# First shared-expert group moved ahead of the expert blocks, attention banks regrouped, probabilities scaled before their transposes

## Chip, cores and metric

One Trainium2 chip, one core. The time is the device time of one execution of the whole program, in microseconds. Three runs of the kernel before gave 2755.38, 2759.39 and 2763.37 us: median 2759.39 us.

## The reference, cut to what matters

```python
def block(x):                                  # [1, 512, 64, 64]
    h = _ln_c(x)                               # per-token LayerNorm over channels
    # 1x1 projection to q, k, v; 3x3 depthwise convolution; rotary embedding of q and k
    attn = einsum('nahwe,nahwkle->nahwkl', q, kg) * scale     # 7 x 7 neighbourhood, 8 heads of 64
    attn = softmax(attn.reshape(..., 49), axis=-1)
    out = einsum('nahwp,nahwpe->nahwe', attn, vg)
    x1 = x + w_out @ out + b_out
    t = _ln_t(x1)                              # 4096 tokens of 512
    shared = einsum(silu(gate(t)) * up(t), shared_w_down) / 2      # 2 shared experts of 256
    top-6 of 64 routed experts of width 256, capacity 768 rows each, gates from the softmax
    return x1 + shared + sparse
```

All arithmetic is float32.

## The kernel before, in words

The program is four stages, each a block in which every engine runs its own hand-written order, with a barrier between them.

`project_and_convolve` (to about 600 us) makes q, k and v. The change leaves it alone.

`attention_and_routing` (about 600 to 1183 us) has 32 tiles T of 128 queries; a tile is 4 units, a unit u is two heads' worth of one window of 196 keys. TensorE (`block.tensor`, L670 to L677) runs step i as `score_heads(i + 2)`, `turn_heads(i)`, `tail(i)`, `value_heads(i - 1)`. VectorE runs `mask_heads(i + 2)` and `tail(i)` (L859 to L862); ScalarE runs `copy_turned(i)`, `tail(i)`, sometimes `tile_queries`, then `exp_heads(i + 2)` (L744 to L752). Scores go to three PSUM banks `ps_s`, one head to a bank; the two transposed probability blocks of a head go through `ps_t` and, copied, through the value product into `ps_o`. ScalarE's exponential (L711) also gives the row sums `total`. Once per tile VectorE takes their reciprocals (L775), GpSimd widens them to 128x512 (`widen`, L914 to L920, two multiplies), TensorE spreads them over the partitions with a product with `K_SAME` (L653) into `ps_x`, and VectorE multiplies the copied output `raw_o` by them into `aoT` (L815).

Token tiles r (128 tokens, 32 of them) follow in the tails: the step `tokens_at(i, k)` is i = 19 + 4r + k. k = 0 is the output projection (L663, PE), k = 1 the residual sum and the statistics (L781 to L785, DVE), k = 2 the normalization (L791), k = 5 the transposes of the normalized tile (L627, PE) and their copy (L734, ACT), k = 6 the router product (L634) and its read (L798), k = 7 the largest eight (L821, L822, DVE) and, waiting for them, two small exponentials on ACT (L738, L739), k = 8 the gates and the choice (L838 to L845), k = 10 the ranks, k = 11 slots (L807, L808) and k = 12 rows (L827 to L833). All of projection, transposes, logits, ranks and the spreading product use the one bank `ps_x`, so each waits for the reader of the one before: L622 makes the transposes of one tile wait until L781 of the next has read the projection. Four residues of i mod 4 thus carry fixed extra work: 3 (projection; rows and gates on DVE), 0 (residual sum; transposes), 1 (router), 2 (slots and the largest eight). `tile_queries` comes four times in 16 units, at i mod 16 = 4, 7, 10, 13, behind the tail of ScalarE's step and ahead of its exponentials. GpSimd also adds the bias (L900), takes powers (L904) and scatters ids (L910).

```python
for i in range(-2, LAST):                      # L744, ScalarE
    if 0 <= i < UNITS:
        copy_turned(i)
    tail(i)
    ...
    if 0 <= i + 2 < UNITS:
        exp_heads(i + 2)
```

`expert_blocks` (to about 2397 us) runs 216 blocks of 128 gathered rows: gather (L1069), transposes on DVE (L1208), up product (L1102), SiLU, product, down product (L1120). It starts with the fetch of the lists of ids (L1074) and of the first weights (L1024), then also loads the shared weights `up` and `down` (L1031).

`shared_and_combine` (to the end) loads the normalized tokens of `tn_d` again, transposes them on TensorE (L1316), copies them (L1357), and for 8 groups of 512 tokens does the shared gate and up products (L1325, L1329: 32 products of 128x128 by 512 a group) and the down products (L1337: 16 a group), two groups pipelined. DVE forms row numbers `place` a group ahead (L1380 to L1387), multiplies the hidden rows (L1395), adds six gathered rows to a tile (L1403, AHEAD = 2 tiles before they are needed) and last the shared output (L1412). GpSimd gathers the rows (L1304).

Of the kernel before, what the change touches and what calls it, by code (L numbers as in the profile page):

```python
# [12 lines left out]
C = 512  # L13
IMG = 64
N = IMG * IMG
P = 128
# [426 lines left out]
def attention_and_routing(nc, x_tok, masks, w_out, b_out, router_w, router_b, q_d, k_d, v_win, x1_d, tn_d, ids_d,  # L443
                          k_sb, gates, experts_of, slots_of, starts, blocks):
# [7 lines left out]
    with ExitStack() as ctx:  # L452
# [14 lines left out]
        inv = [sb(f"inv{s}", [P, NH]) for s in range(2)]  # L467
        inv_wide = [sb(f"inv_wide{s}", [P, CC, SIDE, Q_COLS]) for s in range(2)]
        raw_o = [sb(f"raw_o{s}", [P, C]) for s in range(2)]
# [3 lines left out]
        tnT = sb("tnT", [P, C])  # L473
# [18 lines left out]
        lists_f = sb("lists_f", [1, NB // 32, P // 32, 32])  # L492
# [6 lines left out]
        q_tiled, widened = sem("q_tiled"), sem("widened")  # L499
        strip_in, xt_in, x1_out, tn_out, ids_out = [  # L500
            [sem(f"{n}{s}") for s in range(2)] for n in ("strip_in", "xt_in", "x1_out", "tn_out", "ids_out")]
        v_in = [sem(f"v_in{s}") for s in range(4)]
        w_in, setup, zeroed = sem("w_in"), sem("setup"), sem("zeroed")
        scored, masked, exp_done, turned, turn_copied, value_done, o_copied = [
            sem(n) for n in ("scored", "masked", "exp_done", "turned", "turn_copied", "value_done", "o_copied")]
        inv_done, spread, heads_done, projected, x1_done, var_done, rstd_done, tn_done, tnT_done, tnT_copied = [
            sem(n) for n in ("inv_done", "spread", "heads_done", "projected", "x1_done", "var_done", "rstd_done", "tn_done", "tnT_done", "tnT_copied")]
# [16 lines left out]
        with nc.Block() as block:  # L524
            @block.sync
            def _(sp):
# [23 lines left out]

                load_strip(0)
# [11 lines left out]
                for T in range(NT + 5):  # L563
                    if 0 <= T - 5 < NT:
                        store(T - 5)
                    if 2 <= T - 3 < NT:
                        load_x(T - 3)
                    for n in range(2 * T + 4, 2 * T + 6):
                        if n < 2 * NT:
                            load_values(n)  # L570
                    if T % TILES_A_STRIP == TILES_A_STRIP - 1 and T // TILES_A_STRIP + 2 < STRIPS:
                        load_strip(T // TILES_A_STRIP + 2)
                for s in range(2):
                    sp.wait_ge(x1_out[s], 16 * (NT // 2))
                    sp.wait_ge(tn_out[s], 16 * (NT // 2))
                sp.wait_ge(map_done, 1)

            @block.tensor
            def _(pe):
                ident = k_sb[:, K_ID:K_ID + P]  # L580

                def score_heads(u):
# [3 lines left out]
                    if w == 0 and t == 0:  # L586
                        pe.wait_ge(strip_in[s % 2], 16 * (s // 2 + 1))
                        pe.wait_ge(q_tiled, NH * (s + 1))
                    for a in range(2):
                        m, h = 2 * u + a, 2 * (w % 2) + a  # L590
                        wait(pe, masked, m - 2)
                        nc.tensor.matmul(ps_s[m % 3][:, 0:KEYS].rearrange("p (r c) -> p r c", c=K_COLS), q_tile[s % 2][:, h, t, :],  # L592
                                         k[s % 2][:, h, :, FIRST_COL[t]:FIRST_COL[t] + K_COLS], start=True, stop=True).then_inc(scored, 1)

                def turn_heads(u):
                    pe.wait_ge(exp_done, 2 * u + 2)
# [7 lines left out]
                def value_heads(u):  # L604
                    n, w = divmod(u, 2)
                    pe.wait_ge(turn_copied, u + 1)
                    if w == 0:
                        pe.wait_ge(v_in[n % 4], 16 * (n // 4 + 1))
                        wait(pe, o_copied, 2 * (n - 1))
# [8 lines left out]
                def tail(i):  # L618
                    r = tokens_at(i, 5)
                    if r is not None:  # L620
                        pe.wait_ge(tn_done, r + 1)
                        wait(pe, x1_done, min(r + 2, NT))  # L622
                        wait(pe, logits_read, r)
                        wait(pe, ranks_read, r - 1)
                        for c in range(CC):
                            at = slice(c * P, (c + 1) * P)
                            last = nc.tensor.transpose(ps_x[:, at], tn[r % 2][:, at], ident)  # L627
                        last.then_inc(tnT_done, 1)
                    r = tokens_at(i, 6)
                    if r is not None:  # L630
                        pe.wait_ge(tnT_copied, r + 1)
                        nc.tensor.matmul(ps_x[:, 0:E], ones[0:1, :], rb[:, :], start=True, stop=False)
                        for c in range(CC):
                            last = nc.tensor.matmul(ps_x[:, 0:E], tnT[:, c * P:(c + 1) * P], rw[:, c, :], start=False, stop=c == CC - 1)  # L634
                        last.then_inc(logits_done, 1)
                    r = tokens_at(i, 10)
                    if r is not None:
# [3 lines left out]
                        nc.tensor.matmul(ps_x[:, P:P + E], k_sb[:, K_BEFORE:K_BEFORE + P], taken[:, :], start=True, stop=True)  # L641
                        nc.tensor.matmul(ps_x[:, P + E:P + 2 * E], ones[:, :], taken[:, :], start=True, stop=True).then_inc(ranked, 1)
                    T = tile_at(i, 6)
                    if T is not None:
                        pe.wait_ge(widened, 2 * (T + 1))
                        wait(pe, heads_done, T)
                        if tokens_at(i, 3) is not None:
                            pe.wait_ge(x1_done, tokens_at(i, 3) + 1)
                        if tokens_at(i, 7) is not None:
                            pe.wait_ge(logits_read, tokens_at(i, 7) + 1)  # L650
                        if tokens_at(i, 11) is not None:
                            pe.wait_ge(ranks_read, tokens_at(i, 11) + 1)
                        nc.tensor.matmul(ps_x[:, :], k_sb[:, K_SAME:K_SAME + P], inv_wide[T % 2][:, :, :, :].rearrange("p h r c -> p (h r c)"),  # L653
                                         start=True, stop=True).then_inc(spread, 1)
                    r = tokens_at(i, 0)
                    if r is not None:
                        pe.wait_ge(heads_done, min(TILES_A_STRIP * (r // 4 + 1) + r % 4, NT))
                        if tokens_at(i, 8) is not None:
                            pe.wait_ge(logits_read, tokens_at(i, 8) + 1)
                        if tokens_at(i, 12) is not None:  # L660
                            pe.wait_ge(ranks_read, tokens_at(i, 12) + 1)
# [31 lines left out]
            def _(act):  # L693
# [9 lines left out]
                def exp_heads(u):  # L703
                    T, h = divmod(u, CC)
                    if h == 0:
                        wait(act, inv_done, T - 1)
                    wait(act, turned, u - 3)
                    for a in range(2):
# [3 lines left out]
                                             accum_out=total[T % 2][:, 2 * h + a:2 * h + a + 1]).then_inc(exp_done, 1)  # L712

# [5 lines left out]
                def tail(i):  # L719
                    for half in range(2):  # L720
                        T = tile_at(i, 3 + 2 * half)
                        if T is not None:
                            n = 2 * T + half
                            act.wait_ge(value_done, 2 * (n + 1))
                            wait(act, heads_done, T - 1)
                            for a in range(2):
                                at = slice(a * HD, (a + 1) * HD)
                                nc.scalar.activation(raw_o[T % 2][at, :].rearrange("p (h r i c) -> p h r i c", h=CC, r=SIDE, c=SIDE)[:, :, :, half, :],
                                                     ps_o[n % 2][at, :].rearrange("p (h a r c) -> p h a r c", a=2, r=SIDE, c=SIDE)[:, :, a, :, :], ACT.Copy).then_inc(o_copied, 1)
                    r = tokens_at(i, 5)  # L730
                    if r is not None:
                        act.wait_ge(tnT_done, r + 1)
                        wait(act, logits_done, r)
                        nc.scalar.activation(tnT[:, :], ps_x[:, :], ACT.Copy).then_inc(tnT_copied, 1)  # L734
# [9 lines left out]
                for i in range(-2, LAST):  # L744
# [10 lines left out]
            def _(dve):  # L755
# [3 lines left out]
                def mask_heads(u):  # L759
                    s, t = divmod(u // 2, WINDOWS)  # L760
                    kind = 3 * (0 if s == 0 else 2 if s == STRIPS - 1 else 1) + (0 if t == 0 else 2 if t == WINDOWS - 1 else 1)
                    for a in range(2):
                        m = 2 * u + a
                        dve.wait_ge(scored, m + 1)
                        wait(dve, exp_done, m - 3)
                        settled(dve, passed)
                        nc.vector.tensor_tensor_reduce(score[m % 4][:, :], ps_s[m % 3][:, 0:KEYS], mask[:, kind, :], -SCALE, 3e38, ALU.add, ALU.min,  # L767
                                                       low[:, m % 8:m % 8 + 1]).then_inc(masked, 1)

                def tail(i):  # L770
                    T = tile_at(i, 3)
                    if T is not None:
                        dve.wait_ge(exp_done, 2 * CC * (T + 1))
# [758 lines left out]
```

## Time and profile before

| | |
|---|---|
| median of three runs | 2759.39 us |
| profiled execution, its own time | 2760.99 us |
| its span, first to last instruction | 2759.1 us |
| PE busy | 2487.7 us (90%) |
| DVE / ACT / POOL busy | 1506.1 / 815.5 / 1367.8 us |
| mean granted TensorE clock | 0.955 of 2.4 GHz |
| DMA | 427.08 MB, mean 155 GB/s |

PE is busy nine tenths of the span. Each float32 matmul appears as two records; a record's duration overlaps that of the next, so the pace is read from starts, not from durations.

### The profile page before, as it was taken

Reading aid. Unit: us, or ns where it says so; the run is one execution under the profiler, and the core shown is the slowest. Engines: PE = TensorE matmul, PEld = TensorE weight load, DVE = VectorE, ACT = ScalarE, POOL = GpSimd, SP = SyncE. Lnnn points to the kernel's source line nnn. Section 1 sums busy time; section 2 is a strip of 40 time slices with the busy share of each in tenths; the row PEclk is TensorE's granted clock in tenths of the full one; section 3 lists DMA queues with packets and bytes.
Section 4 is the critical chain, followed back from the end, with each engine's and each line's share of the span. In section 5 each row is a group of like instructions: output and inputs, shape, how many; then the busy total and the mean of one; then the engine's idle time right before and its main releaser. Section 6 shows DMA issues by size and latency. Waiting matters only on the chain. (4 is left out here: it accounts for less than half of the span.)

```text
span 2759.1 us, 34431 instructions
## 1 busy us (share of the span) xinstructions
PE 2487.7 (90%) x8107; PEld 1303.5 (47%) x8108; DVE 1506.1 (55%) x2724; ACT 815.5 (30%) x1966; POOL 1367.8 (50%) x1440
## 2 busy tenths in 40 slices
PE   6589999629999988559999999999999999799999
PEld 3244444227777776324444444444444444344443
DVE  6999899944677777622222222222222222266675
ACT  3333222127565654112222222222222222211110
POOL 4000010001455555666676767666767676376654
PEclk9799999859999999669999999999999999899999
DMA  5066051464454442156855444664455655376665
GB/s 171 4 107 108 14 113 24 91 192 130 135 149 140 141 135 87 39 207 236 318 189 166 165 161 148 221 224 143 165 188 190 207 167 165 119 226 222 223 197 163
DMA packets 189043, 427.08 MB, mean 155 GB/s; under 512 B 38931, under 2 KB 68883, under 8 KB 179220
## 3 DMA queue, kind: packets, MB, share of 16 engines
q1 hardware_dynamic: 108436, 261.65, 31.2%
q0 software_dynamic: 49408, 107.66, 13.2%
q10 hardware_dynamic: 31104, 56.64, 5.5%
q8 instruction: 44, 0.72, 0.1%
q14 instruction: 51, 0.42, 0.1%
HBM read 301.39 MB, written 124.42 MB: 154 GB/s over the span
## 5 line engine op out<-in xcount | busy, mean ns | idle before, releaser
L1069 POOL DMA_INDIRECT xg<-tn_d,quarter x864 | 814.9, 943 | 354.2 <-issue 257.1
L1102 PE MATMUL ps_u<-w,xT 128*128 x1728 | 785.4, 597 | 28.4 <-DVE xT L1208 28.2
L1213 DVE TENSOR_TENSOR h<-sg,ps_u 128x256 f32<-128x256 f32 x216 | 90.9, 421 | 808.0 <-ACT sg L1156 808.0
L1102 PEld LDWEIGHTS ps_u<-w,xT 128*128 128x128 f32 x1728 | 313.2, 191 | 346.4 <-issue 345.9
L388 DVE SCALAR_TENSOR_TENSOR acc<-raw,tp,acc 128x4096 f32<-128x4096 f32 x90 | 403.2, 4487 | 11.3 <-ACT acc L309 8.0
L1120 PE MATMUL ps_y<-w,hT 128*128 x864 | 406.1, 592 | 1.5 <-ACT hT L1151 1.5
L242 PE MATMUL ps_q<-xn,wt 128*128 128x512 f32 x768 | 342.8, 601 | 0.0
L1304 POOL DMA_INDIRECT got<-rows_d,place x192 | 210.0, 1094 | 150.4 <-DVE o L1403 59.8
L1208 DVE STREAM_TRANSPOSE xT<-xg 128x512 f32<-128x512 f32 x216 | 239.4, 1109 | 42.9 <-DMA xg<-tn_d,quarter 24.4
L1120 PEld LDWEIGHTS ps_y<-w,hT 128*128 128x128 f32 x864 | 164.1, 190 | 207.9 <-issue 207.9
L242 PEld LDWEIGHTS ps_q<-xn,wt 128*128 128x128 f32 x768 | 145.5, 194 | 169.4 <-issue 169.1
L1156 ACT ACTIVATE sg<-ps_u 128x256 f32<-128x256 f32 x216 | 82.7, 383 | 470.4 <-PE ps_u L1102 470.4
L910 POOL DMA_INDIRECT ids_d<-token,row_to x192 | 192.1, 1000 | 56.8 <-issue 56.8
L1163 ACT ACTIVATE y<-ps_y 128x512 f32<-128x512 f32 x216 | 129.0, 597 | 293.9 <-PE ps_y L1120 293.9
L440 POOL TENSOR_SCALAR diag<-k_sb,tp 128x128 f32<-128x128 f32 x12 | 21.6, 1809 | 365.1 <-PE ps_l L262 365.1
L614 PEld LDWEIGHTS ps_o<-probT,v 98*128 98x128 f32 x1024 | 130.4, 193 | 29.3 <-issue 26.8
L300 ACT ACTIVATE raw<-ps_q 128x512 f32<-128x512 f32 x96 | 57.3, 600 | 282.9 <-PE ps_q L242 219.1
L767 DVE CUSTOM_DVE_ANT_0 score<-ps_s,mask 128x196 f32<-128x196 f32 x256 | 86.5, 360 | 98.0 <-PE ps_s L592 89.4
L614 PE MATMUL ps_o<-probT,v 98*128 98x128 f32 x1024 | 137.7, 278 | 0.0
L1151 ACT ACTIVATE hT<-ps_h 128x256 f32<-128x256 f32 x216 | 82.8, 383 | 148.1 <-ACT y L1163 137.2
L900 POOL TENSOR_TENSOR xt<-xt,bo_all 128x512 f32<-128x512 f32 x32 | 41.3, 1289 | 169.7 <-DMA ids_d<-zeros 169.5
L663 PE MATMUL ps_x<-wo,aoT 128*128 128x512 f32 x256 | 122.3, 623 | 3.3 <-DVEq L804 2.5
(186 smaller groups left out, 2904.7 us busy)
## 6 DMA issues: line engine op xcount, KB each, us to landing
w<-in_experts SPq DMA_DIRECT2D x64, 1536.0 KB
rows_d<-y ACTq DMA_DIRECT2D x216, 256.0 KB
v<-v_win SPq DMA_DIRECT2D x64, 392.0 KB
v_win<-tmp SPq DMA_DIRECT2D x256, 56.0 KB
k<-k_d SPq DMA_DIRECT2D x8, 1792.0 KB, 12.4
xg<-tn_d,quarter POOLq DMA_INDIRECT x864
rows_d<-zero SPq DMA_DIRECT2D x10, 1024.0 KB
acc<-in_x_tok SPq DMA_DIRECT2D x32, 256.0 KB, 3.5
```

The lines of the kernel that those rows point to most:

```text
L242: last = nc.tensor.matmul(ps_q[n % 4][:, :], wt[i % W_SLOTS_][:, c, :], xn[:, c, n * CH:(n + 1) * CH], start=c == 0, stop=c == CC - 1)
L388: nc.vector.scalar_tensor_tensor(a, raw[i % 2][:, dy:dy + IMG, dx:dx + IMG], tp[:, i, t:t + 1], a, ALU.mult, ALU.add).then_inc(conv_done i ...
L614: last = nc.tensor.matmul(ps_o[n % 2][:, h * P:(h + 1) * P], v[n % 4][0:K_PART, c, h * P:(h + 1) * P], probT[u % 3][0:K_PART, at:at + P], ...
L663: last = nc.tensor.matmul(ps_x[:, :], aoT[r // 4 % 2][:, c, 2 * (r % 4):2 * (r % 4) + 2, :], wo[:, c, :], start=c == 0, stop=c == CC - 1)
L910: nc.gpsimd.indirect_dma_start(out=ids_d, out_offset=bass.IndirectOffsetOnAxis(row_to[r % 2][:, c:c + 1], 0), in_=token[r % 2][:, :], in_o ...
L1069: nc.gpsimd.indirect_dma_start(out=xg[s][:, f, :], out_offset=None, in_=tn_d.rearrange("n (q c) -> (n q) c", q=QS), in_offset=bass.Indirec ...
L1102: last = nc.tensor.matmul(ps_u[s % 2][:, :], xT[s % 2][:, c * P:(c + 1) * P], w[:, bass.ds(slot, 1), c * 2 * F:(c + 1) * 2 * F].rearrange( ...
L1120: last = nc.tensor.matmul(ps_y[i % 2][:, :], hT[i % 2][:, c * P:(c + 1) * P], w[:, bass.ds(slot, 1), UP + c * C:UP + (c + 1) * C].rearrang ...
L1163: nc.scalar.activation(y[i % R][:, :], ps_y[i % 2][:, :], ACT.Copy).then_inc(y_copied, 1)
L1208: nc.vector.transpose(xT[i % 2][:, :].rearrange("p (k b f) -> p f k b", f=QS, b=Q), xg[i % R][:, :, :].rearrange("p f (k a) -> p f k a", a ...
L1213: nc.vector.tensor_tensor(h[s % 2][:, :], sg[s % 2][:, :], ps_u[s % 2][:, F:2 * F], ALU.mult).then_inc(h_done, 1)
L1304: nc.gpsimd.indirect_dma_start(out=got[t % 4][c][:, :], out_offset=None, in_=rows_d, in_offset=bass.IndirectOffsetOnAxis(place[g % 2][:, a ...
```

## The change

In attention, `total` is inverted for each unit (a 128x2 reciprocal on DVE, issued between `mask_heads(i + 2)` and `tail(i)`), and ScalarE multiplies the probabilities of unit i + 1 by it between its own tail and `exp_heads(i + 2)`. The transposes wait for that (`shared_out`). `widen`, the spreading product and the DVE multiply are gone; ScalarE copies the value product straight into `aoT`. The scores of the two heads of a unit share one bank, 256 columns apart, in two banks instead of three; the mask of the first waits for both. The bank so freed is `ps_r`: transposes of normalized tiles, logits and ranks move there from `ps_x`. Each copied transposed tile `tnT` (two buffers now) is also stored to DRAM as `tnT_d`.

Group 0 of the shared expert moves to the start of the expert stage: its 48 products, SiLUs and hidden products run before the first block, its output is copied to `sh`; VectorE's first hidden product precedes its reading of the ids, and the row numbers of two groups (`PLACED = 2`) are formed there. `up` is loaded during attention, the transposed tokens of groups 0, 1 and 2 at the start of the expert stage.

The combine stage loses the reload, the transposes and their copies, and starts at group 1. VectorE's order is `hidden(t)`, row numbers in every fourth turn, `add_rows(t)`, `add_shared(t)`, no longer two tiles ahead.

```diff
-        ps_s = [ps(f"ps_s{b}") for b in range(3)]
+        ps_s = [ps(f"ps_s{b}") for b in range(2)]
...
-        ps_x = ps("ps_x")
+        ps_x, ps_r = ps("ps_x"), ps("ps_r")
+        HALF = CH // 2
...
+                def store_turned(r):
+                    sp.wait_ge(tnT_copied, r + 1)
+                    sp.dma_start(group_of(tnT_d, r * P, P), tnT[r % 2][:, :].rearrange("p (c t) -> p c t", t=P)).then_inc(tnT_out[r % 2], 16)
...
+                    wait(pe, masked, 2 * (u - 1))
                     for a in range(2):
...
                 def turn_heads(u):
-                    pe.wait_ge(exp_done, 2 * u + 2)
+                    pe.wait_ge(shared_out, 2 * u + 2)
...
                         pe.wait_ge(tn_done, r + 1)
-                        wait(pe, x1_done, min(r + 2, NT))
...
-                        nc.tensor.matmul(ps_x[:, :], k_sb[:, K_SAME:K_SAME + P], inv_wide[T % 2][:, :, :, :].rearrange("p h r c -> p (h r c)"),
-                                         start=True, stop=True).then_inc(spread, 1)
...
+                def share_heads(u):
+                    act.wait_ge(inv_done, u + 1)
+                    for a in range(2):
+                        m = 2 * u + a
+                        nc.scalar.activation(prob[m % 8][:, :], prob[m % 8][:, :], ACT.Copy, scale=inv[u % 2][:, a:a + 1]).then_inc(shared_out, 1)
...
+                    if 0 <= i + 1 < UNITS:
+                        share_heads(i + 1)
                     if 0 <= i + 2 < UNITS:
                         exp_heads(i + 2)
...
-                        dve.wait_ge(scored, m + 1)
+                        dve.wait_ge(scored, 2 * u + 2)
...
+                def share_heads(u):
+                    T, h = divmod(u, CC)
+                    dve.wait_ge(exp_done, 2 * u + 2)
+                    wait(dve, shared_out, 2 * (u - 1))
+                    nc.vector.reciprocal(inv[u % 2][:, :], total[T % 2][:, 2 * h:2 * h + 2]).then_inc(inv_done, 1)
...
-                        nc.vector.tensor_tensor(aoT[s % 2][:, :, :, t * Q_COLS:(t + 1) * Q_COLS],
-                                                ps_x[:, :].rearrange("p (h r c) -> p h r c", r=Q_ROWS, c=Q_COLS),
-                                                raw_o[T % 2][:, :].rearrange("p (h r c) -> p h r c", r=Q_ROWS, c=Q_COLS), ALU.mult).then_inc(heads_done, 1)
...
+                sp.dma_start(tnT[0][:, :, :], group_of(tnT_d, 0, CH)).then_inc(first_in, 16)
                 for expert in range(W_SLOTS):
                     wait(sp, w_in, 16 * expert)
                     load(expert)
...
                 def first():
+                    for f in range(SC):
+                        shared_up(f)
+                    for t in range(TILES):
+                        shared_down(t)
                     up(0, 0, expert_of(0), weights(0))
+                    pe.wait_ge(sh_copied, TILES)
...
                 def first():
+                    link(nc.vector.tensor_scalar(spare_row[:, :], k_sb[:, K_P:K_P + 1], float(NB * P), None, ALU.add))
+                    shared_hidden(0)
                     list_rows(0, 0, 1)
                     for i in range(4):
                         quarters(0, i)
+                    shared_hidden(1)
                     list_rows(1, 1, NB // Q)
+                    shared_hidden(2)
                     turn_x(0, 0)
+                    shared_hidden(3)
                     turn_x(0, 1)
+                    for g in range(PLACED):
+                        places(g)
                     gated(0, 0)
                     quarters(1, 0)
...
-                for t in range(TILES):
-                    turn_tokens(t)
-                for g in range(GROUPS + 1):
+                for g in range(1, GROUPS + 1):
...
+                for t in range(NT):
+                    if t < SC * (GROUPS - 1):
+                        hidden(t)
+                    if t % TILES == 1 and PLACED + t // TILES < GROUPS:
+                        places(PLACED + t // TILES)
+                    add_rows(t)
+                    add_shared(t)
```

## Rows read from the trace of the kernel before

**Rows 1.** Busy time by stretch; us, engine busy (count), clock, DMA share, GB/s

```profile
604.00:654.00 50.00, 47.70 (x319) 43.60 (x320) 18.55 (x94) 40.71 (x127) 5.97 (x9) 0.91 0.49 160
654.00:1080.00 426.00, 393.47 (x2398) 312.04 (x2395) 304.57 (x1143) 254.76 (x805) 215.89 (x244) 0.99 0.46 136
...
1097.00:1169.00 72.00, 44.80 (x145) 26.93 (x143) 47.18 (x165) 7.96 (x31) 48.66 (x49) 0.69 0.14 45
...
1183.00:1211.00 28.00, 0.00 (x1) 0.01 (x1) 5.52 (x16) 1.28 (x1) 16.02 (x17) 0.50 0.59 210
...
2408.00:2756.00 348.00, 344.65 (x880) 157.26 (x880) 224.53 (x305) 35.82 (x60) 209.02 (x191) 0.99 0.66 211
```

**Rows 2.** Timeline of PE in attention, 908 to 929 us; start, us, engine, line

```profile
908.66 0.83 PE L592 MATMUL ps_s<-k,q_tile 128*128 128x196 f32 x4
...
909.76 1.02 PE L653 MATMUL ps_x<-inv_wide,k_sb 128*128 128x512 f32 x2
910.62 1.06 PE L614 MATMUL ps_o<-probT,v 98*128 98x128 f32 x8
...
912.18 0.60 PE L601 MATMUL ps_t<-k_sb,prob 128*98 128x128 f32 x4
912.62 3.60 PE L663 MATMUL ps_x<-wo,aoT 128*128 128x512 f32 x8
...
917.62 0.60 PE L601 MATMUL ps_t<-k_sb,prob 128*98 128x128 f32 x4
919.58 0.63 PE L627 MATMUL ps_x<-k_sb,tn 128*128 128x128 f32 x4 [1.37 <-issue]
...
928.79 2.74 PE L663 MATMUL ps_x<-wo,aoT 128*128 128x512 f32 x6
```

**Rows 3.** Timeline of DVE in attention, 909 to 912 us

```profile
909.38 0.36 DVE L767 CUSTOM_DVE_ANT_0 score<-ps_s,mask 128x196 f32<-128x196 f32 x1 [0.87 <-PE ps_s L592]
...
910.00 0.56 DVE L807 TENSOR_TENSOR picked<-chosen,rank 128x384 f32<-128x384 f32 x1
910.59 0.55 DVE L808 TENSOR_REDUCE slots_of<-picked 128x6 f32<-128x384 f32 x1
...
911.78 0.22 DVE L821 MAX8 big<-logit 128x8 f32<-128x64 f32 x1
912.03 0.16 DVE L822 TENSOR_SCALAR nbig<-big 128x1 f32<-128x1 f32 x1
```

**Rows 4.** Timeline of ACT in attention, 912 to 913 us

```profile
912.23 0.35 ACT L738 ACTIVATE expo<-logit,nbig 128x64 f32<-128x64 f32 x1 [1.66 <-DVE nbig L822]
...
912.85 0.44 ACT L711 ACTIVATE prob<-score,low 128x196 f32<-128x196 f32 x1
```

**Rows 5.** Groups by form, 660 to 1080 us; busy, mean ns, idle before

```profile
L717 ACT ACTIVATE probT<-ps_t 98x512 f32<-98x512 f32 x105 | 62.0, 590 | 92.5 <-PE ps_t L601 92.4
...
L700 ACT ACTIVATE q_tile<-q 64x512 f32<-64x512 f32 x48 | 30.0, 625 | 0.9
...
L827 DVE TENSOR_SCALAR fits<-slots_of 128x6 f32<-128x6 f32 x24 | 25.6, 1066 | 0.0
```

**Rows 6.** Timeline of the start of the expert stage, 1188 to 1218 us

```profile
1188.59 21.12 SPq L1024 DMA_DIRECT2D w<-in_experts  x4
...
1211.00 6.62 PE L1102 MATMUL ps_u<-w,xT 128*128 x8 [28.24 <-DVE xT L1208]
```

**Rows 7.** Combine stage: PE timeline, then DVE groups of 2400 to 2760 us

```profile
2402.84 1.11 PE L1316 MATMUL ps_x__0<-k_sb,tn 128*128 128x128 f32 x4 [5.89 <-DMA tn<-tn_d]
...
2558.16 3.60 PE L1325 MATMUL ps_g__1<-tnT,up 128*128 128x512 f32 x8
2561.59 3.60 PE L1329 MATMUL ps_u__1<-tnT,up 128*128 128x512 f32 x8
...
L1403 DVE SCALAR_TENSOR_TENSOR o<-got,gates,o 128x512 f32<-128x512 f32 x160 | 120.3, 752 | 5.7
...
L1380 DVE TENSOR_TENSOR chosen_<-k_sb,experts_of 128x1536 f32<-128x1536 f32 x8 | 14.0, 1752 | 0.0
```

More of the change, by code:

```diff
@@ L472, in attention_and_routing @@
         tn = [sb(f"tn{s}", [P, C]) for s in range(2)]
-        tnT = sb("tnT", [P, C])
+        tnT = [sb(f"tnT{s}", [P, C]) for s in range(2)]
         stats, moments = sb("stats", [P, 6]), sb("moments", [P, 2])
@@ L732, in tail @@
                         act.wait_ge(tnT_done, r + 1)
-                        wait(act, logits_done, r)
-                        nc.scalar.activation(tnT[:, :], ps_x[:, :], ACT.Copy).then_inc(tnT_copied, 1)
+                        wait(act, logits_done, r - 1)
+                        wait(act, tnT_out[r % 2], 16 * (r // 2))
+                        nc.scalar.activation(tnT[r % 2][:, :], ps_r[:, :], ACT.Copy).then_inc(tnT_copied, 1)
                     r = tokens_at(i, 7)
@@ L925, in _ @@
                 add_bias(0)
-                for T in range(TILES_A_STRIP + 1):
-                    widen(T)
                 for r in range(NT + 3):
@@ L975, in pipeline, with expert_blocks @@
     last(last_turn)
-def expert_blocks(nc, experts, tn_d, ids_d, rows_d, k_sb, blocks, shared):
+def expert_blocks(nc, experts, tn_d, tnT_d, ids_d, rows_d, k_sb, blocks, sh_up, sh_down, sh_down_w, tnT, sh, place, PLACED, gates, experts_of, slots_of, starts):
+    TILES = CH // P
     UP, DOWN = CC * 2 * F, FC * C
@@ L1028, in _ @@
                     load(expert)
-                for n, (to, src) in enumerate(shared):
-                    sp.dma_start(to[:, :, :], src).then_inc(shared_in[n], 16)
+                    if expert == 0:
+                        sp.dma_start(sh_down[:, :, :], sh_down_w).then_inc(down_in, 16)
+                sp.dma_start(tnT[1][:, :, :], group_of(tnT_d, CH, CH)).then_inc(groups_in, 16)
+                sp.wait_ge(sh_up_done, SC)
+                sp.dma_start(tnT[0][:, :, :], group_of(tnT_d, 2 * CH, CH)).then_inc(groups_in, 16)
                 last_turn = last_used(sp)
@@ L1057, in _ @@
                 settled(sp, passed)
-                for n in range(len(shared)):
-                    sp.wait_ge(shared_in[n], 16)
+                sp.wait_ge(groups_in, 32)
             @block.gpsimd
@@ L1167, in first @@
                 def first():
+                    for f in range(SC):
+                        act.wait_ge(sh_gate, f + 1)
+                        wait(act, sh_h, f)
+                        nc.scalar.activation(sh_sg[:, :], ps_sg[:, :], ACT.Silu).then_inc(sh_silu, 1)
+                    for t in range(TILES):
+                        act.wait_ge(sh_down_done, t + 1)
+                        nc.scalar.activation(sh[:, t, :], ps_y[t % 2][:, :], ACT.Copy, scale=0.5).then_inc(sh_copied, 1)
                     silu(0, 0)
@@ L1449, in program @@
         blocks = Blocks(sb)
+        up = sb("up", [P, CC, 2 * SH])
         if True:
[L1451 to L1453 removed]
+            attention_and_routing(nc, x_tok, masks, w_out, b_out, router_w, router_b, q_d, k_d, v_win, x1_d, tn_d, tnT_d, ids_d,
+                                  k_sb, gates, experts_of, slots_of, starts, blocks, up, sh_up)
+        down = sb("down", [P, SC, C])
+        tnT = [sb(f"tnT_g{s}", [P, CC, CH]) for s in range(2)]
+        sh = sb("sh", [P, CH // P, C])
+        place = sb("place", [P, NT * TOPK], i32)
+        PLACED = 2
         if True:
[L1455 removed]
+            expert_blocks(nc, experts, tn_d, tnT_d, ids_d, rows_d, k_sb, blocks, up, down, sh_down, tnT, sh, place, PLACED, gates, experts_of, slots_of, starts)
         if True:
[L1457 removed]
+            shared_and_combine(nc, up, down, tnT, sh, place, PLACED, tnT_d, x1_d, rows_d, out, k_sb, gates, experts_of, slots_of, starts)
 def shape_constants():
```

276 lines of the change are left out of this document (122 added, 154 removed).

## The prediction

> **What bounds the kernel now.** I read the busy time by stretch first [rows 1]. PE is busy 394 of 426 us in attention's main phase and 345 of 348 us in the combine stage; the expert blocks between them are PE's too, and the change leaves their pace alone. So what counts is PE's work and PE's idle time. PE does nothing in the 28 us between the routing and the first block. In the first 50 us of attention ACT, at 41 us busy, is close to full.
>
> Then one tile of attention step by step [rows 2]. From projection to projection is 16.17 us (912.62 to 928.79). The transposes L627 start at 919.58, while the turn before them started at 917.62 and takes 0.44 (912.18 to 912.62): 1.5 us are waited, the wait on the residual sum that the shared bank imposes. Nothing else in the tile waits; the work is about 14.7 us. Last, the two seams: the first expert product [rows 6] and the first product of the combine stage [rows 7].
>
> **Attention, part by part.** The spreading product takes PE 0.86 us a tile (909.76 to 910.62, [rows 2]). It goes, and with `ps_r` the wait of 1.5 us goes. PE's work is then 13.85 us a tile.
>
> What is late next is the scaling. In ScalarE's step with i mod 4 = 2 it stands behind the small exponentials of the router, and these behind VectorE's tail. I follow that path from the start of the scores, 908.66. The first mask starts 0.72 later [rows 2, 3]. Now it waits for the second score too, one half of the scores' 0.67 us later: 1.05. Two masks and the rest of their issue take 0.55 to 0.62: 1.60. The reciprocal of 128x2 is not in the trace; it is bounded by nothing and by a mask's 0.36, and I take 0.11, since it is tiny. Slots and reduction take 0.59 each (910.00 to 910.59 to its successor), the largest eight 0.25 to L822 (911.78 to 912.03), and the exponential starts 0.20 after that [rows 3, 4]. The DVE multiply that stood between is gone. Both exponentials take 0.62 (912.23 to 912.85). That is 3.95 us. The two scalings, 128x196 from SBUF to SBUF, are not in the trace: the nearest row is the exponential of the same size, 0.44, and the 128x64 one at 0.35 is a floor. A pair is 0.70 to 0.90; I take 0.85 with the hand-over. The turn may start at 4.80.
>
> PE gets to that turn after 912.18 minus 908.66 less the spreading product, 2.66 us. So PE waits 2.14 us a tile, where before it waited 1.5. The period is 13.85 + 2.14 = 16.0 us against 16.17: 0.2 us less for each of the 25 tiles that have router work, **5 us less**. Bounds from the scaling alone: 0.1 us a tile either way, 3 us.
>
> `tile_queries`, two activations of 0.625 [rows 5], also stands ahead of the scaling. Before, it stood ahead of exponentials needed two steps later and was covered. Its cover goes: at i mod 16 = 10 its 1.25 us add whole to the path above. At i mod 16 = 4 the path is mask, reciprocal and the copies of the turned scores (0.59, L717) and of `tnT`; ScalarE is ready for the next turn some 3.2 us into a step in which PE takes 2.6 us plus the next scores' 0.67. That is level, so 1.2 us comes through. At 13 there is a us of slack and 0.2 comes through, at 7 nothing, under the projection's 3.4. So 2.6 us a strip over six strips: **15 us more**; between 0, if the stalls overlap, and 4 times 1.25 times 6, 30.
>
> The first 19 steps are bounded by ACT. It does per unit 0.59 and two exponentials with their sums, output copies and queries, about 2.1 to 2.4 us; scalings add 0.7. From [rows 1], 45 us for 19 steps, 2.4 each; after, 2.77 each: **7 us more** (0 to 13).
>
> The end of attention (1097 to 1169, [rows 1]) is a chain of DVE, POOL and PE with the clock at 0.69. GpSimd's scatters and bias set the pace, unchanged. The DVE multiply and a few handovers of the bank go: **4 us less** (0 to 8). Stores of `tnT` are 32 of 256 KB on SP's queue, each behind a copy that ends before the tile store next to it, with v loaded four windows ahead and DMA at 0.46: nothing, or up to 5 us if v comes late. Attention in sum: 5 − 15 − 7 + 4, **13 us longer**.
>
> **Shared group 0 ahead of the experts.** A product of 128x128 by 512 takes (2561.59 − 2558.16)/4 = 0.858 us at the full clock [rows 7]. 48 of them are 41.2 us on PE's path before the first block. Their cover is the idle time. SP issues its first load at 1188.59; four expert loads of 1536 KB issue over 21.12 us, 7 us each [rows 6]. The 1 MB of `tnT` alone would be 4.7 us, behind or with the first weights 11.7: PE begins between 1193 and 1200, I take 1197, 14 us before the 1211.0 of now. The slow start, eight records in 6.62 us at a granted clock near half, is merely moved onto the shared products. DVE reads the ids only after its first hidden product; the row gathers then still finish well before PE is through with the 41 us. Two sets of row numbers, three passes of 1.75 us each [rows 7] and little ones, 12 us, lie beside the 13.7 us of down products; without these they would delay the first gate. Block 0 starts 41 − 14 = **27 us later** (22 to 34).
>
> **The combine stage.** PE has 28 up steps of 8 products and 28 down steps of 4: 336 by 0.858 = 288 us. It no longer waits 5.89 us for a load and turns tokens: its first product can start at 2400.5 in the old clock of the span, not at 2408. With 2.5 us for the slow clock, it ends at 2691.5. POOL, 1.09 us busy a gather [rows 1], some 7.5 us a tile, stays under PE's 10.3. VectorE, six adds of 0.75, hidden and shared 0.7 each, is under it as well, at 6 us, 12 with row numbers, which the next turns take up. But at the end DVE is no longer two tiles ahead. After the last up step four tiles of about 5.3 us are left, 22 us with the add before them, against 13.7 of down products; with the store it ends 11 us after PE, at 2703, where it was 2759.1 (3 after PE): **56 us less** (50 to 62).
>
> Sum: 13 + 27 − 56 = **16 us less**. Against the profiled execution's own 2760.99 this is 2745; it stands 1.6 above the median of the runs, 2759.39, so I give 2744.
>
> **A rule against a row.** L827, on 128x6, lasts 1.07 us on average [rows 5], far above its size; GpSimd runs multiplies and bias at that time. The Trainium skill, page SBUF — State Buffer, section "SBUF: two separate sides", says that VectorE in a two-port mode and GpSimd share one port pair as an exclusive lock, held for a whole instruction. By that the row is a wait for GpSimd, with which its 1.07 us agrees, and with the widening multiplies gone it would be shorter: the slower rival below would not come about, and the sum stays 2744.
>
> **Rivals.**
> *Scaling hides (0.12).* If ScalarE's path is shorter than I count, PE is at 13.85 us a tile, 2.3 less than now: 58 us over 25 tiles, plus 4 from the end, less 7 for the start, 55 less instead of 13 more. Total 2676. For it: ACT busy is only 255 of 426 us. Against: the chain above is a chain of waits, not of load.
> *Queries don't show (0.14).* 2744 − 15 = 2729.
> *VectorE late, slower (0.14).* The reciprocal of the step with i mod 4 = 3 waits for ScalarE's exponential, itself behind the late scaling: DVE enters its heaviest tail about 1.6 us later than its mask allows. That tail is 5 us with L827's wait. If it is over 0.3 us longer than now, the mask of the next step, its reciprocal and scaling come after PE wants them, and PE waits a second time. At 1.1 us over (L827's wait once more) it costs 28 us: 2772. It decides from 0.3 us; slower than now from 0.9 us. Against: L827's long mean [rows 5] comes with GpSimd's multiplies beside it, and the change takes the widening away.
> *Cancels (0.12).* The start of the experts costs 34, first steps 13: 2757.
> My forecast itself has 0.48; its own range is 2733 to 2756.
>
> **Chances.** A measurement here tells 0.3%, 8 us, from no change. Faster: 2751 or less, the forecast's larger part (0.36) and both fast rivals, 0.62. Same: 0.22. Slower: 0.16. The range, 2700 to 2776, leaves out the first rival and the ends.
>
> **What would show it.** Wait rows of L601 behind ScalarE's new line, about 2 us once a tile, and none at L627; a period near 16.0, and near 17 to 18.5 where queries fall. The first block's product starting at about 1255 (1211, 13 from attention, and the slow start now ahead of it), and the last PE product 11 us before the end. If L601 waits nowhere, the scaling rival is true; if it waits twice in a tile without queries, the slower one.

## The result, and the profile after

Over 12 runs of each, the kernel after takes 2769.68 us (2764.2 to 2773.53) and the one before 2759.24: the ratio is 1.0037 (95%: 1.0028 to 1.0047), **10.4 us slower**. The forecast was 2744, 15 faster. Single executions far slower than the rest of their kernel (3509.5 and 5335.54 us among the experiments') are in no median or ratio below. The profiled execution took 2772.95 us, the second longest of the 12, with a span of 2771.1 against 2759.1; its stages are set beside those of before. First, busy time by stretch of the kernel after (columns as in [rows 1]):

```profile
605.00:665.00 60.00, 48.13 (x312) 42.71 (x313) 17.17 (x106) 53.67 (x166) 1.27 (x1) 0.91 0.41 136
665.00:1134.23 469.23, 404.78 (x2402) 314.54 (x2401) 284.24 (x1228) 331.42 (x1040) 195.79 (x196) 0.94 0.48 144
1138.00:1208.00 70.00, 41.56 (x164) 26.35 (x162) 46.63 (x170) 8.56 (x32) 47.19 (x47) 0.74 0.24 72
...
2468.00:2768.00 300.00, 290.82 (x672) 127.92 (x672) 218.95 (x295) 16.72 (x28) 214.16 (x192) 0.99 0.77 241
```

The second row runs from the first output projection to the 28th. The same stretch of the kernel before is 434.90 us, a little longer than the one in [rows 1]:

```profile
654.10:1089.00 434.90, 401.25 (x2457) 319.08 (x2456) 310.31 (x1165) 259.65 (x819) 221.21 (x250) 0.99 0.46 135
```

With the seams read from the timelines, the sum is:

| stretch | before | after | difference | forecast |
|---|---|---|---|---|
| to the first scores | 604.17 | 605.36 | +1.2 | 0 |
| first scores to first projection | 50.0 | 59.6 | +9.6 | +7 |
| projections 0 to 27 | 434.9 | 469.2 | **+34.3** | +10 |
| rest of attention, to the experts' first load | 99.6 | 95.5 | −4.1 | −4 |
| experts' first load to the combine stage's first instruction | 1211.6 | 1238.3 | +26.6 | +27 |
| combine | 358.9 | 303.1 | −55.8 | −56 |
| sum | 2759.1 | 2771.1 | +12.0 | −16 |

One row misses widely: attention's main phase. There PE's idle time grew from 33.7 us (434.90 − 401.25) to 64.4, by 30.8; and PE is busy 3.5 us *more*, though 27 spreading products of 0.86 us, 23 us of work, are gone. So the same work takes 27 us longer. The granted clock says why: 0.94 over this stretch against 0.99. Work at 0.06 less of full speed over 469 us is 28 us late, against 4 us at 0.99 over 435: 24 of the 27.

The timeline of PE in the kernel after, in a tile where queries fall in ScalarE's step, and in the next, where none do:

```profile
905.33 0.83 PE L603 MATMUL ps_s<-k,q_tile 128*128 128x196 f32 x4
909.65 1.09 PE L612 MATMUL ps_t<-k_sb,prob 128*98 128x128 f32 x4 [3.49 <-ACT prob L713]
910.53 4.78 PE L658 MATMUL ps_x<-wo,aoT 128*128 128x512 f32 x8
...
922.55 0.90 PE L603 MATMUL ps_s<-k,q_tile 128*128 128x196 f32 x4
...
927.41 0.64 PE L612 MATMUL ps_t<-k_sb,prob 128*98 128x128 f32 x4 [1.87 <-ACT prob L713]
927.89 3.60 PE L658 MATMUL ps_x<-wo,aoT 128*128 128x512 f32 x8
```

Behind the wait of 3.49 us the projection lasts 4.78 instead of 3.60, and the turn 1.09 instead of 0.64. Behind 1.87 us, here, both are at the full pace. The granted clock in the same two places:

```profile
905.00:909.00 4.00, 1.16 (x9) 0.86 (x7) 2.52 (x13) 2.32 (x8) 3.09 (x4) 1.00 0.52 107
909.00:913.00 4.00, 3.35 (x8) 1.86 (x8) 2.14 (x13) 3.66 (x12) 1.48 (x2) 0.57 0.05 7
927.00:931.00 4.00, 3.59 (x12) 1.92 (x13) 2.49 (x10) 3.95 (x15) 2.26 (x2) 1.00 0.31 90
```

PE is busy 1.16 of 4 us in the first slice, and most of the next is at 1.2 GHz, half speed. The main phase has 15 such places; 13 cost 1.7 us each and two 3.4, 29 us in all. Before has one, of 5.1 us. The tiles themselves show it: from projection to projection, a tile that no fall touches takes 16.0 or 16.2 us, and 17.3 where queries delay its turn; those with a fall take 0.2 to 2.5 us longer (the first two and the last left out).

What ScalarE did ahead of these two turns (all engines, kernel after):

```profile
905.17 0.17 DVE L781 RECIPROCAL inv<-total 128x2 f32<-128x2 f32 x1
...
906.87 0.35 ACT L743 ACTIVATE expo<-logit,nbig 128x64 f32<-128x64 f32 x1 [1.63 <-DVE nbig L821]
...
907.50 1.26 ACT L695 ACTIVATE q_tile<-q 64x512 f32<-64x512 f32 x2
...
908.79 0.81 ACT L713 ACTIVATE prob<-prob,inv 128x196 f32<-128x196 f32 x2
...
924.24 0.16 DVE L781 RECIPROCAL inv<-total 128x2 f32<-128x2 f32 x1
...
925.93 0.35 ACT L743 ACTIVATE expo<-logit,nbig 128x64 f32<-128x64 f32 x1 [1.14 <-DVE nbig L821]
...
926.56 0.79 ACT L713 ACTIVATE prob<-prob,inv 128x196 f32<-128x196 f32 x2
```

The reciprocals are there at 905.3 and 924.4; the scaling starts 3.4 and 2.2 us later. Ahead of it stand ScalarE's wait for the router's largest eight (1.63 and 1.14 us), the two exponentials behind that wait (0.63), and in the first case the queries (1.26); the little that is left is the copy of the turned scores, which is needed first anyway. The cost is mostly one of order, not of the scaling's 0.8 us.

The two seams, as the timeline of the kernel after has them:

```profile
1229.72 0.37 SPq L1042 DMA_DIRECT2D tnT_g<-tnT_d  x1
...
1235.27 6.32 PE L1148 MATMUL ps_sg<-tnT_g,up 128*128 128x512 f32 x8 [13.94 <-DMA tnT_g<-tnT_d]
...
1280.31 3.60 PE L1121 MATMUL ps_u<-w,xT 128*128 x8
...
2758.10 3.67 PE L1388 MATMUL ps_y__1<-down,hT 128*128 128x512 f32 x8 [1.65 <-DVE o L1438]
...
2767.90 0.69 DVE L1438 SCALAR_TENSOR_TENSOR o<-ps_y__1,o 128x512 f32<-128x512 f32 x1
```

The first shared product starts 5.5 us after the first load, with the slow start now on it; block 0 starts 50.6 us after that load, where it was 22.4 [rows 6]. At the end PE is done at 2761.8, waits for DVE ahead of its last products (1.65), and DVE ends 6.8 us later.

### The profile page after: what moved, and what is told of

Its sections match the earlier page's. It is cut to its first block and busy times, and to the rows that moved or that the text cites. A ratio compares the mean times of both kernels' runs of the same rounds, so it can differ in the third digit from the quotient of the medians.

```text
span 2771.1 us, 34111 instructions
## 1 busy us (share of the span) xinstructions
PE 2475.6 (89%) x7915; PEld 1282.8 (46%) x7916; DVE 1475.1 (53%) x2789; ACT 883.7 (32%) x2194; POOL 1342.5 (48%) x1376
## 5 line engine op out<-in xcount | busy, mean ns | idle before, releaser
L911 POOL DMA_INDIRECT ids_d<-token,row_to x192 | 198.3, 1033 | 56.5 <-issue 56.2
L905 POOL TENSOR_TENSOR rstd<-var_eps,power 128x1 f32<-128x1 f32 x32 | 18.1, 565 | 290.0 <-DVE var_eps L793 290.0
L658 PE MATMUL ps_x<-wo,aoT 128*128 128x512 f32 x256 | 145.4, 721 | 7.2 <-DVE x L789 7.2
L612 PE MATMUL ps_t<-k_sb,prob 128*98 128x128 f32 x512 | 84.9, 291 | 74.1 <-ACT prob L713 74.1
```

Of the source, the lines that this page charges most:

```text
L658: last = nc.tensor.matmul(ps_x[:, :], aoT[r // 4 % 2][:, c, 2 * (r % 4):2 * (r % 4) + 2, :], wo[:, c, :], start=c == 0, stop=c == CC - 1)
L911: nc.gpsimd.indirect_dma_start(out=ids_d, out_offset=bass.IndirectOffsetOnAxis(row_to[r % 2][:, c:c + 1], 0), in_=token[r % 2][:, :], in_o ...
```

## Experiments

All are edits of the kernel after unless said otherwise, and none changes the result; each ratio is to the kernel before, on the same chip. The first four ran on one chip and the last four on another, so between these two sets, and against the kernel after, the ratios say more than the microseconds. The diffs are of ScalarE's loop over the steps i, of PE's, or of VectorE's.

**The scaling first.** If the order is what costs, the scaling ahead of the tail should give back more than the 10 us.

```diff
                     if 0 <= i < UNITS:
                         copy_turned(i)
+                    if 0 <= i + 1 < UNITS:
+                        share_heads(i + 1)
                     tail(i)
...
-                    if 0 <= i + 1 < UNITS:
-                        share_heads(i + 1)
                     if 0 <= i + 2 < UNITS:
                         exp_heads(i + 2)
```

> ScalarE's scaling stands ahead of its tail and the queries, right behind the copy of the turned scores; nothing else differs. Theory A (a chain of waits: VectorE's tail, the router's exponentials, then the scaling, with TensorE's clock falling behind each long wait): the waits of the turn for the scaling, 62 us in the main phase, nearly vanish, the period of a token tile falls from 17.3 to 14.0 to 14.7 us, the clock of the main phase is 0.98 or more, and the whole takes 2680 to 2705 us against 2770. Theory B (ScalarE simply has too much to do, or VectorE comes late to the next step): the order does not matter much, the period stays at 16 us or more and the whole takes 2750 to 2770 us.

Measured: 2715.53 us, ratio 0.9845 (0.9827 to 0.9862). One move in one engine's order makes the kernel 54 us faster than after and 44 faster than before; main phase 415.4 us. The order is what costs, but the time lies 10 us outside the range of theory A: the waits did not nearly vanish, 27 us of them remain:

```profile
PE ps_t L612 <- ACT prob L713: 27.5, 30, 1.6
PE ps_s L603 <- issue: 4.9, 5, 1.1
```

(Waits of PE from 660 to 1080 us: total, times, longest.) The second row is the reverse side: queries and exponentials now come later, and at times the scores wait for their queries.

**Only the queries last.** The forecast priced the queries' part of the wait at 15 us.

```diff
                     tail(i)
-                    s, u = divmod(i - 4, 16)
...
                     if 0 <= i + 2 < UNITS:
                         exp_heads(i + 2)
+                    s, u = divmod(i - 4, 16)
...
```

> Only the query tiles move, behind the exponentials of the step; the router's exponentials stay ahead of the scaling. Theory A: the 1.2 us that a pair of queries adds ahead of the scaling twice a strip goes, 15 us of waiting, and some of the low clock behind the longest waits with it: 2745 to 2757 us. Theory B (queries never showed): within 4 us of 2770.

Measured: 2754.8, ratio 0.9995 (0.9984 to 1.0007), 15 below after. The wait rows of PE (660 to 1110 us), first of the kernel after, then of this run:

```profile
PE ps_t L612 <- ACT prob L713: 61.0, 32, 3.5
```

```profile
PE ps_t L612 <- ACT prob L713: 46.9, 27, 2.2
PE ps_s L603 <- issue: 9.2, 6, 1.5
```

The queries took 14 us of the turn's waits, and 9 of these come back at the first scores of each strip, six times. So only 5 us of waiting are gone. The clock of the main phase is 0.96 here and 0.94 after, which would be most of the rest; but one profile each does not show that the move raised it, since the run "Rows ahead" below has 0.96 with attention's code unchanged.

**The wait filled with work.** This separates idle time from its consequence for the clock. In each step with a projection, PE does two products of 128x128 by 512 into `ps_x`, which the projection then overwrites: work that nobody needs, at a place where PE would wait.

```diff
                         score_heads(i + 2)
+                    r = tokens_at(i, 0)
+                    if r is not None and i < UNITS:
+                        wait(pe, x1_done, r)
+                        for c in range(2):
+                            nc.tensor.matmul(ps_x[:, :], ident, wo[:, c, :], start=True, stop=True)
                     if 0 <= i < UNITS:
                         turn_heads(i)
```

> Two more products of 128x128 by 512 (1.7 us at the full clock), whose result is overwritten, are issued on TensorE in the place of the long wait, ahead of the turn in each step with a projection; the waits for the scaling stay. Theory A (a fall of the clock behind the waits costs 20 to 28 us on top of the waits): the clock of the main phase goes from 0.94 to 0.98 or more, the projection behind the wait takes its 3.4 us again, and the whole takes 2742 to 2755 us although TensorE does more. Theory C (the time lies in the waits alone, the clock does no harm): 2770 to 2780 us.

Measured: 2748.74 (2744.45 to 2751.47), ratio 0.9964 (0.9947 to 0.998). TensorE gets some 48 us of extra work (28 steps of 1.72) and the kernel is **21 us faster** than after. Its windows, PE groups (665 to 1080 us) and the filled place in its timeline:

```profile
665.00:1120.00 455.00, 434.58 (x2537) 329.69 (x2536) 288.56 (x1230) 331.73 (x1042) 198.74 (x198) 0.99 0.50 148
```

```profile
L658 PE MATMUL ps_x<-wo,aoT 128*128 128x512 f32 x200 | 90.0, 593 | 0.0
...
L672 PE MATMUL ps_x<-wo,k_sb 128*128 128x512 f32 x98 | 46.1, 592 | 0.0
```

```profile
914.16 0.83 PE L603 MATMUL ps_s<-k,q_tile 128*128 128x196 f32 x4
914.82 1.88 PE L672 MATMUL ps_x<-wo,k_sb 128*128 128x512 f32 x4
916.85 0.64 PE L612 MATMUL ps_t<-k_sb,prob 128*98 128x128 f32 x4
917.33 3.60 PE L658 MATMUL ps_x<-wo,aoT 128*128 128x512 f32 x8
```

The clock is back at 0.99, and a projection record back at 593 ns. In the kernel after it is 707 on average (PE's groups from 665 to 1134 us; before, the same group is 592):

```profile
L658 PE MATMUL ps_x<-wo,aoT 128*128 128x512 f32 x216 | 119.9, 707 | 0.0
```

The turn comes no earlier for it: most tiles take 16.0, 16.2 or 17.3 us here too, just what tiles without a fall take in the kernel after. From projection 0 to 27 TensorE is busy 428.5 us here; less the 48 that is 380.5, against 404.8 after. So the gain is the clock's, and that is the cause of the miss, shown and sized: 21 us by this run, 24 by the windows.

**Attention of before, the rest of after.** It keeps the stores of `tnT` and the load of `up`, and nothing of the change in how heads are shared.

Against the kernel before, attention has this added, and a wait of ScalarE's copy of the transposed tile for the store before it (cut here):

```diff
+                def store_turned(r):
+                    sp.wait_ge(tnT_copied, r + 1)
+                    sp.dma_start(group_of(tnT_d, r * P, P), tnT[:, :].rearrange("p (c t) -> p c t", t=P)).then_inc(tnT_out, 16)
...
+                    if T == 14:
+                        sp.dma_start(up[:, :, :], sh_up).then_inc(shared_in, 16)
```

> The attention stage of before, with only the stores of the transposed tiles and the load of up added, and the expert and combine stages of the change. Theory A (the whole loss is in attention's engines, 40 us, the rest of the change brings 29): 2726 to 2735 us, attention as long as before. Theory D (the added stores and loads are a part of attention's loss): attention some 5 to 15 us longer than before and 2736 to 2750 us.

Measured: 2731.4 (three executions, 2728.5 to 2735.4), ratio 0.9897 (0.9876 to 0.9919). The other two parts together gain 28 us, where 29 was forecast (27 against 56). The experts' first load comes at 1190.8 against 1188.6, and 2.1 of these 2.2 us are there before the first scores: the 32 stores cost next to nothing. So attention's new engine work costs 38 us, where 13 was forecast, and turns the gain into a loss. Its clock is also telling:

```profile
656.00:1091.00 435.00, 401.51 (x2460) 319.55 (x2458) 310.36 (x1165) 259.76 (x819) 221.32 (x250) 0.99 0.53 156
PE ps_x L639 <- issue: 34.8, 26, 2.2
```

(Its window from 656 to 1091 us, and PE's waits from 660 to 1110.) 26 waits of 1.3 us on average leave the clock at 0.99.

**Scaling first and queries last.** If both moves give what each gave alone, they add.

```diff
                         copy_turned(i)
+                    if 0 <= i + 1 < UNITS:
+                        share_heads(i + 1)
                     tail(i)
-                    s, u = divmod(i - 4, 16)
...
-                        share_heads(i + 1)
                     if 0 <= i + 2 < UNITS:
                         exp_heads(i + 2)
+                    s, u = divmod(i - 4, 16)
...
```

> Both moves at once: the scaling ahead of ScalarE's tail, the query tiles behind the exponentials. With the scaling first alone, tiles of 13.8 us stand beside tiles of 15 to 19 us, and 25 us of waits for the scaling are left. Theory A (the queries hold up the exponentials, which the next scaling needs): the rest of the waits shrinks to under 15 us, the mean period goes from 15.3 to 14.3 to 14.8 us, and the whole takes 2690 to 2705 us. Theory B (what is left is ScalarE's sheer load, 0.85 of the time): the order does not help any more, 2710 to 2720 us.

Measured: 2723.76, ratio 0.9879 (0.9863 to 0.9896): a miss. It is *slower* than the scaling first alone, by 8 us (0.9879 against 0.9845). Its waits of PE (660 to 1080 us):

```profile
PE ps_t L612 <- ACT prob L713: 22.7, 24, 1.3
PE ps_s L603 <- issue: 11.4, 6, 2.0
```

The turn waits 5 us less than with the scaling first alone, the first scores of a strip 6.5 us more. Queries moved last are late for their strip. PE's idle time in the main phase is thus nearly the same (33.4 against 31.8 us); most of the 6 us by which that phase is longer (421.4 against 415.4) goes with the clock, 0.97 against 0.98.

**Only the router's exponentials last.** The scaling then stands behind copies and queries, but no longer behind the wait for VectorE's largest eight. `router_exp` is L743 and L744, taken out of the tail.

```diff
                     tail(i)
...
                     if 0 <= i + 1 < UNITS:
                         share_heads(i + 1)
+                    router_exp(i)
                     if 0 <= i + 2 < UNITS:
                         exp_heads(i + 2)
```

> Only the two small exponentials of the router move, behind the scaling; output copies, the copy of the transposed tile and the query tiles stay ahead of it. Theory A (the 2.1 us wait once a tile is VectorE's tail and these exponentials, nothing else): that wait goes, only the tiles with queries keep a wait of 1 to 1.5 us, the clock of the main phase is 0.97 or more, the whole takes 2700 to 2725 us. Theory E (any work ahead of the scaling would do the same): at least half of the waits stay, 2735 to 2755 us.

Measured: **2709.35**, ratio 0.9827 (0.981 to 0.9843), the lowest median, though its interval overlaps that of the scaling first. One wait moved behind one pair of instructions gives 60 us against after, 50 against before. Main phase 411.6 us, of which 23.8 are still waits of the turn, none over 1.2. In most strips three tiles wait: in two the queries stand directly ahead of the scaling (waits of 1.1 to 1.2), in the third ScalarE waits for VectorE's reciprocal. The timeline of DVE and POOL ahead of that one:

```profile
950.63 0.17 DVE L784 RECIPROCAL inv<-total 128x2 f32<-128x2 f32 x1 [0.60 <-ACT prob L706]
...
950.90 2.00 DVE L830 TENSOR_TENSOR gates<-gate,fits 128x6 f32<-128x6 f32 x1
951.58 1.28 POOL L904 TENSOR_TENSOR xt<-xt,bo_all 128x512 f32<-128x512 f32 x1
```

The gates, 128x6, take 2.00 us and end with GpSimd's addition of the bias, at 952.9. The next reciprocal comes at 956.5, ScalarE waits 0.95 us for it, and PE 0.93 for ScalarE. That is the path of the forecast's slower rival, seen once a strip and in the last three tiles, each time behind an operation on 128x6 that ends with that addition, and worth a us each time. What a better place for the queries would give back stays open, since last of all they were late.

**Rows ahead in the combine stage.** The end of the combine stage is VectorE's. Its adds are drawn forward, one tile from t = 10 and two from t = 14; attention is that of after.

```diff
-                    add_rows(t)
+                    upto = min(t + 1 + (t >= 10) + (t >= 14), NT)
+                    while added < upto:
+                        add_rows(added)
+                        added += 1
                     add_shared(t)
```

> The changed kernel with VectorE forming the gathered sums of a token tile two tiles ahead again in the combine stage (one from tile 10 on, two from tile 14 on); attention untouched. If the end of the stage is VectorE's backlog of four tiles, as the prediction had it (11 us after TensorE), the last product of TensorE is followed by 3 us in place of the 9 of the changed kernel and the whole takes 2758 to 2764 us against 2770. If TensorE or the gathers set the end, within 3 us of 2770.

Measured: 2761.25 (2752.66 to 2763.67), ratio 1.0006 (0.9995 to 1.0018), 8.4 below after. The timeline of its end:

```profile
2745.41 3.67 PE L1388 MATMUL ps_y__1<-down,hT 128*128 128x512 f32 x8 [1.52 <-DVE o L1438]
...
2749.19 0.69 DVE L1438 SCALAR_TENSOR_TENSOR o<-ps_y__1,o 128x512 f32<-128x512 f32 x1 [3.33 <-PE ps_y__1 L1388]
```

Now DVE waits 3.33 us for PE and ends right behind it; the span ends 3.3 us after PE's last product instead of 9.3. The VectorE backlog at the end was real, and worth 6 us. The rest of the 8.4 lies elsewhere, and the profile shows one place where it can. This execution (2754.2) spent less time in an attention stage whose code is that of after, from projection 0 to 27:

```profile
661.72:1123.80 462.08, 397.66 (x2403) 311.22 (x2401) 283.99 (x1228) 331.00 (x1040) 195.73 (x196) 0.96 0.50 146
```

PE is idle 64.4 us as in the profile of after, but the clock falls 12 times and not 15, and the phase is 7 us shorter. What the same waits cost in clock is thus 15 us more than in before here, and 24 in the other execution.

**The same with scaling first and queries last.**

> Scaling first, queries last and the gathered sums two tiles ahead: the gains should add, since they lie in different stages. Theory A: 8 to 10 us below the run with both moves alone, 2682 to 2697 us. If the gathers or VectorE fall behind TensorE: no more than 3 us below it.

Measured: 2716.96, ratio 0.9851 (0.9835 to 0.9867), 6.8 below that attention alone, where 8 to 10 was expected. Again the span ends 3.3 us after PE's last product and not 9.3, so the 6 us add whole; the total was missed mainly because it stood on the miss above. Router's exponentials last together with rows ahead was not tried.

## Why the prediction was wrong

**The step that failed.** "So PE waits 2.14 us a tile, where before it waited 1.5. The period is 13.85 + 2.14 = 16.0 us against 16.17". The wait was right: 1.87 to 1.95 us in tiles without queries, 3.3 to 3.5 where they fall. In idle time the main phase was to grow by (2.14 − 1.5) × 25 + 15 = 31 us and grew by 30.8, and a tile without queries that no fall touches takes the 16.0 us of the forecast. But the step priced a wait as the time that PE stands still, and put its effect on the clock at nothing, without a reason. The waits also took the granted clock of the work behind them down, 0.99 to 0.94, which is 24 us by the windows and 21 by the run that filled them; an execution with the same waits showed 15. With 21 to 24, the sum of −16 would have been +5 to +8; measured were +12 between the profiles, +10.4 between the medians.

**The rest of attention.** The chain was right step by step: in the tile from 922.55 the scaling starts 4.01 us after the scores (3.95 taken) and the turn 4.86 (4.80). The reciprocal is 0.16 us and hands over in 0.08, the pair of scalings 0.81 (0.85 taken). That the queries add to the path was right, with 1.3 us more in the wait at i mod 16 = 10 and a wait of 1.17 us of its own at 4 (1.25 and 1.2 taken). That moving them gave 15 us, as taken, is partly luck: 9 of the 14 us of waits came back elsewhere. The first steps were +9.6 for +7. The stores cost nearly nothing, as taken. No PE wait on `ps_r` remains in the main phase, and VectorE was not late in a tile without queries, so the slower rival did not decide.

**The seams.** +26.6 for +27, though by two errors that cancel: PE starts 2.9 us earlier than the 8.4 taken, but the 48 products with the slow start and the handing over to block 0 take 45.0 us, not 41.2. The combine stage gave 55.8 for 56; with the store, the span ends 9.3 us after PE (11 taken), DVE 6.8 after it.

**The rivals.** "Scaling hides" gave 2676 if the turn waits nowhere. It never quite happened, but with the order changed the kernel came to 2709: of the 83 us below before that this rival promised, 50 were there, behind one wait. "VectorE late, slower", 2772, was nearest to the measured time, and that is luck: no tile without queries waits a second time, and its 28 us for such waits stand where the clock's 21 to 24 were. "Cancels", 2757, went by larger costs at the seam and in the first steps; the seam cost what the forecast said. The range reached 2776 and held the time; the side was wrong, with 0.16 on slower.

**The rule.** L827 of before, 1.07 us [rows 5], was to shorten with GpSimd's widening gone. In the kernel after the same operation (L826) has a mean of:

```profile
L826 DVE TENSOR_SCALAR fits<-slots_of 128x6 f32<-128x6 f32 x24 | 18.4, 769 | 0.0
```

0.77 us, shorter as forecast, yet still five times its neighbours' 0.15. The mean mixes two kinds: 11 of the 24 take 0.15 to 0.23 us, and 13 take 1.24 to 1.57, each of these ending some 0.04 us after a GpSimd bias addition, which is still there; the 2.00 us above ends with one too. The Trainium skill (page SBUF — State Buffer, section "SBUF: two separate sides") says that a VectorE operation in a two-port mode, or one with two inputs in SBUF against a GpSimd operation that reads SBUF, and the GpSimd operation shut each other out for a whole instruction. The ends of these rows agree with that; the start of the 2.00 us does not quite, as its record begins 0.68 us ahead of that of the addition which it seems to wait for.

## What to carry to other kernels

An engine's order decides more than its load: before a new step goes into a hand-written order, look at which *waits* stand ahead of it, and put the step whose reader is the bound engine ahead of them. When a change moves a wait on TensorE, price it twice, as idle time and as the clock of the work behind it. The cheapest test of the second is to fill the wait with useless products and see whether the kernel gets faster.

## What was not expected of the hardware

**The same wait does not always cost clock.** Before has 26 waits of 0.9 to 1.8 us and one fall of the clock; after has 33 of 0.7 to 3.5 us and 15 falls, and the same attention in "Rows ahead" has 12. Of its waits of 1.95 us some are followed by half speed and some are not. In the router-last version one of 1.17 us is (windows, then PE's timeline behind that wait):

```profile
909.00:913.00 4.00, 3.03 (x19) 2.79 (x20) 2.82 (x11) 3.92 (x13) 1.83 (x2) 0.84 0.88 235
913.00:918.00 5.00, 5.00 (x22) 4.87 (x23) 2.11 (x10) 1.65 (x7) 3.91 (x4) 0.50 0.35 109
```

```profile
909.97 0.64 PE L612 MATMUL ps_t<-k_sb,prob 128*98 128x128 f32 x4 [1.17 <-ACT prob L713]
...
912.79 2.02 PE L625 MATMUL ps_o<-probT,v 98*128 98x128 f32 x8
```

Here PE is busy the whole of five us at 1.2 GHz, after a wait shorter than most of before's. What decides it stays open. What is shown is a trend with exceptions (0.94 and 0.96 with 64 us of idle time, 0.97 to 0.98 with 24 to 33, but 0.99 with the 34 us of before) and that work in the wait restores it.

**Back to back, the scaling is cheap.** Two of 0.45 us finish in 0.81, and the second starts 0.36 after the first.
